# A decoder layer on eight cores: the order of loads, splits and products before the first head pair

**Profiler page.** The page is one execution under the profiler, slowest core; times in us unless marked ns, Lnnn a source line. Parts: engine busy times, 40 slices in busy tenths (PEclk is TensorE's granted clock), DMA queues, the critical chain, the costliest instruction groups (busy, mean ns, idle before and its releaser), DMA issues.

```text
span 223.3 us, 3770 instructions; the slowest of 8 cores (219.1 to 223.3 us)
## 1 busy us (share of the span) xinstructions
PE 197.0 (88%) x1436; PEld 142.7 (64%) x1436; DVE 146.9 (66%) x349; ACT 111.0 (50%) x220; POOL 26.4 (12%) x28
## 2 busy tenths in 40 slices
PE   0867899999999999999979987789999999999960
PEld 0666678888797969878969976324444444646750
DVE  0422666887876776585885554998888888463383
ACT  3335865546425452444212264427668666596332
POOL 8305500000000740000000006600000000000000
PEclk9997999999999999999999999958999999999997
DMA  5999540000020599006000004112100000000002
GB/s 134 248 165 338 219 188 4 0 3 1 23 74 0 83 121 155 19 3 235 3 1 0 0 0 104 40 36 59 51 0 0 4 5 4 1 3 0 0 0 94
DMA packets 8769, 13.51 MB, mean 60 GB/s; under 512 B 1200, under 2 KB 6000, under 8 KB 8752
## 3 DMA queue, kind: packets, MB, share of 16 engines
q1 hardware_dynamic: 8480, 13.01, 22.8%
q0 software_dynamic: 128, 0.26, 1.5%
q10 hardware_dynamic: 144, 0.00, 0.0%
HBM read 9.57 MB, written 0.52 MB: 45 GB/s over the span
## 4 chain that ended last, share of the span: by engine, by line
PE 68%; DVE 15%; DMA 7%; ACT 3%; issue 2%; SPq 2%; ACTq 0%; DVEq 0%
PE ps_PJ L320 18%; PE ps_OA L572 7%; DMA arena<-in_w_vg 6%; PE ps_T L561 5%; DVE rowmax L962 4%; PE ps_S L393 4%; PE ps_T L320 4%; PE ps_S L538 4%; PE ps_OB L427 3%; PE ps_OA L427 3%; DVE state L842 2%; PE ps_S L320 2%; PE ps_PJ L561 2%; PE ps_OB L406 2%; PE ps_OB L424 2%
## 5 line engine op out<-in xcount | busy, mean ns | idle before, releaser
L962 DVE TENSOR_REDUCE rowmax<-ps_S 128x1 f32<-128x512 f32 x43 | 28.4, 684 | 7.5 <-PE ps_S L538 6.2
L783 ACT ACTIVATE arena<-ps_T 128x512 f32<-128x512 f32 x43 | 24.6, 597 | 11.5 <-PE ps_T L561 11.3
L572 PE MATMUL ps_OA<-arena,v 128*32 128x256 f32 x256 | 20.4, 391 | 0.2 <-ACT arena L776 0.2
L538 PE MATMUL ps_S<-keys_area,arena 96*128 96x512 bf16 x43 | 17.2, 408 | 2.0 <-DMA arena<-arena 1.3
L561 PE MATMUL ps_T<-arena,keys_area 98*128 98x256 bf16 x86 | 16.7, 283 | 0.0
L674 ACT ACTIVATE arena<-ps_PJ 128x512 f32<-128x512 f32 x16 | 9.6, 597 | 14.2 <-PE ps_PJ L320 14.2
L962 DVE TENSOR_REDUCE rowmax<-ps_PJ 128x1 f32<-128x512 f32 x21 | 14.4, 686 | 2.4 <-PE ps_PJ L538 1.5
L783 ACT ACTIVATE arena<-ps_PJ 128x512 f32<-128x512 f32 x21 | 12.5, 596 | 6.0 <-PE ps_PJ L561 5.9
L320 PE MATMUL ps_PJ<-ta_hi,wqk_hi 128*128 128x512 f32 x32 | 14.1, 439 | 1.0 <-DVE wqk_lo L826 1.0
L831 DVE SCALAR_TENSOR_TENSOR arena<-arena 128x512 f32<-128x512 f32 x16 | 11.0, 691 | 3.8 <-ACT arena L675 3.6
L561 PEld LDWEIGHTS ps_T<-arena,keys_area 98*128 98x128 bf16 x86 | 7.5, 101 | 8.7 <-issue 6.3
(11 more groups left out here) (238 smaller groups left out, 498.3 us busy)
## 6 DMA issues: line engine op xcount, KB each, us to landing
keys_area<-arena SPq DMA_DIRECT2D x12, 128.0 KB, 5.9
arena<-arena SPq DMA_DIRECT2D x24, 64.0 KB, 2.5
keys_area<-in_w_vg SPq DMA_DIRECT2D x2, 512.0 KB, 15.3
keys_area<-in_w_qk SPq DMA_DIRECT2D x2, 512.0 KB, 16.2
arena<-in_w_out SPq DMA_DIRECT2D x2, 512.0 KB, 4.3
arena<-in_dft SPq DMA_DIRECT2D x1, 768.0 KB, 5.5
xw<-in_ctx_turned SPq DMA_DIRECT2D x2, 256.0 KB, 4.7
arena<-in_w_kv SPq DMA_DIRECT2D x2, 256.0 KB, 5.6
```

The source lines that it names most:

```text
L538: pe.matmul(ps[bank][:], qs[0:STACK, h, t * P:(t + 1) * P], ks[0:STACK, h, :], start=True, stop=True).then_inc(full_dve[bank], 1)
L572: last = pe.matmul(ps[OA][32 * j:32 * j + 32, 0:HALF], v2[:, kt, 4 * (grp % 4) + j, :], probs[:, n % 2, j, :], start=(kt == 0), stop=(kt = ...
L783: act.activation(probs[:, n % 2, 2 * jj:2 * jj + 2, :], ps[bank][:].rearrange("p (h t) -> p h t", h=2), ACT.Exp).then_inc(evacuated[bank], 1)
L962: dve.tensor_reduce(dst, ps[bank][:], X, ALU.max).then_inc(evacuated[bank], 1)
```

**Starting point.**

| what | value |
|---|---|
| time, median of 3 runs | 226.35 us (226.18 to 226.37) |
| the profiled execution: its time, its span | 225.14 us, 223.3 us |
| TensorE busy | 197.0 us (88%) |
| VectorE busy | 146.9 us (66%) |
| ScalarE busy | 111.0 us (50%) |
| GpSimd busy | 26.4 us (12%) |
| chain that ended last | TensorE 68%, VectorE 15%, DMA 7%, ScalarE 3% |
| granted TensorE clock, 0 to 10, 10 to 20, 20 to 30, 30 to 40 us | 1.00, 0.95, 0.88, 1.00 |

**Computes.**

```python
# causal linear attention, gated
qkv = (x @ w_qkv).reshape(b, t, 3, 16, 64)
q, k, v = qkv[:, :, 0], qkv[:, :, 1], qkv[:, :, 2]
gate = sigmoid(x @ w_gate)
q, k = elu(q) + 1, elu(k) + 1
numerator, denominator = ...            # cumulative sums of k v and of k, read by q
x = layernorm(x + ((numerator / (denominator + 1e-6)) * gate) @ w_out)
# softmax attention over ctx
qh, kh, vh = heads(x @ W_q + b_q), heads(ctx @ W_k + b_k), heads(ctx @ W_v + b_v)
x = layernorm(x + softmax(qh @ kh.T / 4) @ vh @ W_o + b_o)
# Fourier layer
x = layernorm(x + real(ifft(fft(x) @ w)) + bias)
```

**Change tried.** The input and the first values/gate weights become two pieces each, by halves of the contraction, and they and QK0 are loaded, split and multiplied ahead of the context's pieces. The first group's four products are accumulated in four banks. VectorE does the first pair's elu ahead of the split of VG1 and of the context values' bias. Two of the three bias rows are loaded after the parts of the keys, and VG2, VG3, QK2 and QK3 once VG1 is split.

```diff
-        CTX0, KEY, CTX1, VALUE, XT, VG0, QK0, VG1, QK1, VG2, VG3, OUT0, QK2, QK3, OUT1, QO = range(16)
+        XT0, VG00, XT1, VG01, QK0, CTX0, KEY, CTX1, VALUE, VG1, QK1, VG2, VG3, OUT0, QK2, QK3, OUT1, QO = range(18)
+        VG0 = (VG00, VG01)
...
-            XT: (ta_hi[:], ta_lo[:], k_tiles(raw[:, 4096:5120]), x_turned),
-            VG0: (wvg_hi[:, :, 0], wvg_lo[:, :, 0], k_tiles(raw[:, 1024:2048]), w_vg[0]),
+            XT0: (ta_hi[:, 0], ta_lo[:, 0], raw[:, 4096:4608], x_turned[:, 0]),
+            XT1: (ta_hi[:, 1], ta_lo[:, 1], raw[:, 4608:5120], x_turned[:, 1]),
+            VG00: (wvg_hi[:, 0, 0], wvg_lo[:, 0, 0], raw[:, 1024:1536], w_vg[0][:, 0]),
+            VG01: (wvg_hi[:, 1, 0], wvg_lo[:, 1, 0], raw[:, 1536:2048], w_vg[0][:, 1]),
...
+        FIRST_VALUES = [T0, T1, S0, S1]
...
-            for n in (CTX0, KEY, CTX1, VALUE, XT, VG0, QK0, VG1, QK1):
+            for n in range(XT0, VG2):
                 load(n)
             sp.dma_start(ident_mask[:], consts).then_inc(ident_landed, 16)
-            load(VG2)
-            wait_split(CTX1)
-            load(VG3)
-            load(QK2)
-            load(QK3)
+            wait_split(VG1)
+            for n in (VG2, VG3, QK2, QK3):
+                load(n)
...
-            pool.dma_start(bv_rows[:], b_v.partition_broadcast(P)).then_inc(rows_landed, 16)
-            pool.dma_start(bo_rows[:], b_o.partition_broadcast(P)).then_inc(rows_landed, 16)
-            pool.dma_start(fb_row[:], f_bias.unsqueeze(0)).then_inc(rows_landed, 16)
+            pool.dma_start(bv_rows[:], b_v.partition_broadcast(P)).then_inc(value_bias_landed, 16)
             for m in range(2):
                 pool.wait_ge(first_part_k, m + 1)
...
+            pool.dma_start(bo_rows[:], b_o.partition_broadcast(P)).then_inc(rows_landed, 16)
+            pool.dma_start(fb_row[:], f_bias.unsqueeze(0)).then_inc(rows_landed, 16)
...
+            for bank in FIRST_VALUES:
+                claim(bank)
+            for c in range(NC):
+                pe.wait_ge(w_lo_done, VG0[c] + 1)
+                for t, bank in enumerate(FIRST_VALUES):
+                    last = three(ps[bank][:], [h[:, c, t * P:(t + 1) * P] for h in ta],
+                                 [wvg_hi[:, c, 0, :], wvg_lo[:, c, 0, :]], c == 0, c == NC - 1)
+                    if c == NC - 1:
+                        last.then_inc(full_act[bank], 1)
+            pe.wait_ge(w_lo_done, QK0 + 1)
+            for side in range(2):
+                project_qk(0, side)
             for bank in SB:
                 claim(bank)
...
-            pe.wait_ge(w_lo_done, VG0 + 1)
-            for n, (g, t) in enumerate(EARLY):
-                if n == FIRST_PAIR_AT:
-                    pe.wait_ge(w_lo_done, QK0 + 1)
-                    for side in range(2):
-                        project_qk(0, side)
-                    pe.wait_ge(w_lo_done, VG1 + 1)
-                values_gate(g, t, TB)
+            pe.wait_ge(w_lo_done, VG1 + 1)
+            for t in range(2):
+                values_gate(1, t, TB)
...
-            for n in range(CTX0, QK0):
+            for n in range(XT0, QK0):
                 split(n)
...
+            act.wait_ge(filled, 6)
+            values_gate(0, 0, FIRST_VALUES)
+            split(QK0)
+            values_gate(0, 1, FIRST_VALUES)
+            split(CTX0)
+            values_gate(0, 2, FIRST_VALUES)
+            split(KEY)
+            values_gate(0, 3, FIRST_VALUES)
+            split(CTX1)
+            split(VALUE)
+            act.wait_ge(w_lo_done, XT1 + 1)
+            for side in range(2):
+                elu(side)
+            split(VG1)
             act.wait_ge(cols_landed, 16)
-            first_of_keys(0)
+            for m in range(2):
+                first_of_keys(m)
             act.activation(bqs_col[:], bq_col, ACT.Copy, scale=QUERY_SCALE)
...
+            split(QK1)
+            for t in range(2):
+                values_gate(1, t, TB)
...
-            for n in range(CTX0, BELOW_PAIRS):
+            for n in range(XT0, VG1):
                 split(n)
+            dve.wait_ge(filled, 5)
+            elu(q1[:, 0, :], 0)
+            elu(k1[:, 0, :], 1)
             split(VG1)
-            split(QK1)
-            dve.wait_ge(filled, 2)
-            dve.wait_ge(rows_landed, 48)
+            dve.wait_ge(value_bias_landed, 16)
             for u, bank in enumerate(OBANK):
...
-            dve.wait_ge(filled, 5)
-            elu(q1[:, 0, :], 0)
-            elu(k1[:, 0, :], 1)
+            split(QK1)
```

More of the change, by code:

```diff
@@ L147, in decoder_kernel @@
         rows_landed = sem("rows_landed")
+        value_bias_landed = sem("value_bias_landed")
         four_landed = sem("four_landed")
@@ L179, in decoder_kernel @@
         }
-        BELOW_PAIRS = QK0 + 1
         SPLIT_IN = {0: (VG2, VG3), 1: (OUT0, QK2), 2: (QK3,), 3: (OUT1,), 4: (QO,)}
         raw_landed = [sem(f"raw_landed_{n}") for n in pieces]
-        EARLY = [(0, t) for t in range(NT)] + [(1, t) for t in range(2)]
-        FIRST_PAIR_AT = 4
         def values_in(p):
@@ L299, in _ @@
                 pool.sem_inc(q_part_ready[1], 1)
-            pool.wait_ge(rows_landed, 48)
+            pool.wait_ge(rows_landed, 32)
             pool.wait_ge(residual_free, 1)
@@ L478, in _ @@
                 for g, t in values_in(p)[:1]:
-                    pe.wait_ge(w_lo_done, (VG0, VG1, VG2, VG3)[g] + 1)
+                    pe.wait_ge(w_lo_done, (VG01, VG1, VG2, VG3)[g] + 1)
                     values_gate(g, t, PJ)
@@ L605, in mix @@
                         add_turned(OUT_SUMS[u], i, (mix_hi, mix_lo), u, c)
-            pe.wait_ge(rows_landed, 48)
+            pe.wait_ge(rows_landed, 32)
             pe.wait_ge(filled, 7)
@@ L676, in values_gate @@
             def values_gate(g, t, banks):
-                bank = banks[t % 2]
+                bank = banks[t % len(banks)]
                 full(bank)
@@ L694, in first_of_keys @@
                 act.drain().then_inc(evacuated[bank], 1)
+            act.wait_ge(filled, 6)
[12 more added lines that the diff above has]
+            split(VG1)
             act.wait_ge(cols_landed, 16)
-            first_of_keys(0)
+            for m in range(2):
+                first_of_keys(m)
             act.activation(bqs_col[:], bq_col, ACT.Copy, scale=QUERY_SCALE)
[L698 to L707, removed]
-                    split(QK1)
-                    for side in range(2):
-                        elu(side)
-                values_gate(g, t, TB)
+            split(QK1)
+            for t in range(2):
+                values_gate(1, t, TB)
             for p in range(PAIRS):
```

**Effect.** The edit saved 1.1% of the run time.

The changed kernel takes 223.51 us (median of 4 runs, 222.36 to 224.05) against 226.36 us before: a ratio of 0.9887, 95% interval 0.9839 to 0.9935. It is 2.85 us faster, where 4.75 were forecast.

A forecast was written before the change was run, and what follows sets the result against it. Before the first head pair, loads and splits were taken to bound TensorE. Scores at 27.3 us instead of 32.26, 5 us earlier, less 0.25 for GpSimd, gave 221.6 us against 226.36, range 220.2 to 224.0.

The forecast's parts named there:

- The first stretch takes 20.6 us from TensorE's start: Before the first head pair: TensorE starts near 6.7 us, the pair's scores at 27.3, 5 us earlier than before.
- Two terms: In the first stretch: twelve matmuls at the slow clock, about 5.1 us, and a query/key weights wait of about 1.5.
- the query/key wait: Before the first pair: TensorE, done near 14.6 us, waits about 1.5 for query/key weights ready near 16.
- The first two pieces are as large as the two before: At the kernel's start: equal piece sizes let TensorE start near 6.7 us, now on half the values/gate product.
- the 27.3 forecast: Start of the first pair's scores: query/key weights ready near 16 us, then four packs of twelve matmuls at 2.8 each.
- The pairs behind shift as a whole: Behind the first pair: mostly TensorE work, so the 5 us gain less 0.25 should carry through.
- If the new wait costs the clock: After the query/key wait: a pack of twelve matmuls takes 4.63 us instead of 2.80, losing 1.8, leaving 223.4.
- The later groups' weights, requested late: At the second pair: weights requested near 24.5 us take 12.57, ScalarE splits past 37, the pair waits; time 227.5.
- 0.25 us for GpSimd slowing VectorE's splits: Before the first pair: 0.25 us taken off the gain because GpSimd work may slow VectorE's splits.

**Why the prediction held in direction and missed 2 us.**

**Main cause.** The kernel is faster because the slowest cores no longer stand in the middle of their first stretch, waiting for the first values/gate weights. On the slowest core of the kernel before TensorE stood 2.96 us for them, and behind that wait the granted clock went to 0.75 and then 0.50, the 1.2 GHz level, between 18 and 22 us. After, it waits 0.92 us, the clock stays at 1.00, and the stretch from the first matmul to the first pair's scores falls from 25.49 to 20.77 us on the slowest cores. The waits are 3.05 us shorter (2.96 and 1.01 before, 0.92 after), and the twelve matmuls behind the long wait had taken 4.63 us where twelve at the full clock take 2.80. A start that is 2.06 us later takes part of the gain back: the first pair comes 2.66 us earlier (32.19 to 29.53). The spans of these two executions differ by 1.9 us, the median times by 2.85.

That the new order removes this wait is shown: with it alone, the loads nearly as before, all eight stretches took 19.34 to 20.93 us and no core lost its clock there. That it brings the whole gain is not shown: TensorE then started at 8.29 us on average, a core lost its clock later, and the kernel took 225.25 us (ratio 0.9967, 0.9909 to 1.0025). With only the new loads and the old order one core still waited 2.55 us and lost its clock, and the kernel took 225.82 us (ratio 0.996, 0.9904 to 1.0016).

The Trainium skill, "TensorE: Matmul & The Clock Gate", in "HAM oscillation — how this bites in real kernels", says that a wait on a DMA between groups of matmuls can send the engine back to the slow clock, so that the next group starts cold. The traces agree that the clock falls behind such a wait: before 34 us it fell on the three cores before the change that had waited 2.01, 2.80 and 2.96 us for those weights, and on none of 40 in the five profiles with the new order; a core before the change that waited 1.88 us, for the query/key weights, kept it. But the next group did not start cold: on the slowest core its first matmul starts at 18.03 us, the next ones come 0.23 apart, and the spacing of 0.43 begins only at 19.11.

Point by point:

- *The first stretch takes 20.6 us from TensorE's start (6.7 to 27.3).* Held: 20.77 on the slowest core, 19.38 to 21.03 on all. Two terms were off, in opposite directions: fourteen matmuls ran 0.43 us apart on the slowest core, not twelve, and the query/key wait was 0.92, not 1.5. That they nearly cancel is luck.
- *The first two pieces are as large as the two before, so TensorE starts near 6.7 again.* This step failed. It started at 8.76 us on the slowest core and at 9.15 on another, because the second piece was there only at 7.36 and 7.74. The size was the same, but other tensors were read. With the sources of the eight pieces of that size swapped, so that the old first tensors were read first, and nothing else changed, it started at 6.01 to 7.67, and the slowest first pair came at 27.62, near the 27.3 forecast. That is one profiled execution, and why those tensors come late stays open.
- *The pairs behind shift as a whole.* Held for the pairs: 7.45 us from the first pair's scores to the second's in both kernels, 80.2 from the first to the eighth. What follows them does not shift as a whole: behind the first pair the slowest cores took 191.1 us before and 191.9 after.
- *If the new wait costs the clock, a pack loses 1.8 us and the time is 223.4.* It did not: the clock was 1.00 behind the wait of 0.92. That the measured 223.51 lies beside this figure is chance.
- *The later groups' weights, requested late, could stall the second pair, for 227.5 us (a figure without a sum behind it).* They did not; requested from 24.94 us on, the two first of them were split at 35.65 and 36.60 without a wait.
- *0.25 us for GpSimd slowing VectorE's splits.* One split took 1.49 us beside a GpSimd subtract where it had taken 1.23, but the first pair did not wait for it.

The forecast read one core, the slowest, and moved all of its gain to the time. The time is the largest of eight. Before, the slowest core had a mean granted clock under 0.9765 in 19 of 21 executions; after, in none of 4. The mean span over all cores fell by 0.98 us (220.95 to 219.97), that of the slowest by 2.48 (224.01 to 221.53): the change took away the tail more than it moved the middle. Part of this may be luck: in the four other kernels with the new order (its loads put back, or other tensors read) the slowest core had such a clock in 7 of 19 executions, through losses behind the first pair where a profile shows them.

What stays open: how the gain divides between the order and the late loads, since each alone gave a ratio (0.9967 and 0.996) whose interval reaches 1. On the mean of the eight cores the loads alone brought the first pair from 29.30 to 27.81 us, as early as the whole change (27.85), and the order alone to 28.41; on the slowest core it came at 30.41 with the loads alone, 29.82 with the order alone and 29.53 with both. The early elu on VectorE was not tried alone.

**What to carry to other kernels.**

Where the first products need several loads, order them so that TensorE can go on from its first piece without a gap: a wait in mid-stretch can cost itself and a slow clock behind it, as the 2.96 us did here; the start that was 2.06 us later cost only itself. On eight cores look at every core's first stretch, not only at the slowest one's: a change that evens them out can be worth more in the time than in the mean, as here (2.48 and 0.98 us). And do not take the landing time of one tensor for that of another of the same size; read it from a trace that loads that tensor there.

**What the runs showed of the hardware that was not expected.**

- Two 256 KB loads issued at 0.74 and 1.21 us let TensorE start at 5.67 to 7.07 us on eight cores when they read the context and its weights, and at 5.80 to 9.15 when they read the input and the values/gate weights. Giving those weights a tensor of their own left 6.05 to 8.13. These are single profiled executions.
- On the slowest core of the changed kernel the first fourteen matmuls start about 0.43 us apart (8.76 to 14.87 us) and the following ones 0.23, while the profile's granted clock reads 1.00 in all these stretches; on the seven other cores the wide spacing lasts for seven to thirteen. In the kernel before the spacing is 0.43 as well from 20 to 22 us, where the granted clock reads 0.50. So here the spacing, not the column, shows that the engine begins at its lower level.
- In the profiles of the kernel before, of the change, of the order alone and of the weights in their own tensor, every core falls to a granted clock of 0.50 to 0.63 in some stretch of 5 us between 140 and 155 us. Three cores of the 32 need 194.6 to 194.9 us behind the first pair (one each before, with the order alone and with the own tensor), where the others have 191.0 to 193.2; these three already read 0.66 to 0.72 from 135 to 140 us. TensorE had just waited 2.21, 2.17 and 1.92 us for a DMA of the second attention there, a fourth core 2.08 (it has the 193.2), the 28 others 1.26 to 1.70. That adds to the spread between executions and is no work of this change.
